# Rotary embedding of a fused transformer kernel: token-major rotation and transposes in place of two extra projections

### What does this kernel compute?

```python
def _xpos(x, downscale):              # x: (B, heads, 128, 16)
    ...
    sin_s = jnp.repeat(sin * scale, 2, axis=-1)
    cos_s = jnp.repeat(cos * scale, 2, axis=-1)
    x1, x2 = (x[..., ::2], x[..., 1::2])
    rot = jnp.stack((-x2, x1), axis=-1).reshape(x.shape)
    return x * cos_s + rot * sin_s
q = _xpos(einsum('bld,hde->bhle', query, W_Q), downscale=False)
k = _xpos(einsum('bld,hde->bhle', key, W_K), downscale=True)
sim = einsum('bhnd,bhsd->bhns', q, k) * decay_mask
...
x = x + xattn0(layernorm(x), ctx)     # a
x = x + ffn0(layernorm(x))            # b
x = x + xattn1(layernorm(x), ctx)     # c
x = x + ffn1(layernorm(x))            # d
```

### What was edited?

The two projections with swapped columns and their weights go. q and k are projected once, token-major (tokens on the partitions, both sequences' channels along the free axis). VectorE multiplies by the cosine table in one operation and by the sine table in two, each reading the neighbouring channel of a pair with a stride of two elements. GpSimd adds as before. TensorE then transposes the rotated q and k (four 128x128 blocks each) into two new ring items, q_T and k_T, and the high and low parts are split from these PSUM banks. On TensorE the transposes stand between the hidden blocks 0 and 1 of d, and hidden block 2 moves ahead of the first score. ScalarE and VectorE change the order of their work to match.

```diff
 AX_X = mybir.AxisListType.X
 
 
-AB_ITEMS = (["x_T", "ctx_T", "q", "q_rot", "k", "k_rot", "v"] + [f"score{p}" for p in range(PAIRS)]
+AB_ITEMS = (["x_T", "ctx_T", "q", "k", "v", "q_T", "k_T"] + [f"score{p}" for p in range(PAIRS)]
             + ["o_T0", "o_T1", "gate", "c_k", "y_T", "out", "x1_T", "c_v", "key", "recept", "mix"])
 CD_ITEMS = (["max_T"] + [f"score{p}" for p in range(PAIRS)] + ["o_T0", "o_T1", "y_T", "out", "x3_T"]
             + [f"hidden{i}" for i in range(NHC)])
...
             return ctx.enter_context(nc.semaphore(name))
 
 
-        names = ["a_q", "a_q_rot", "a_k", "a_k_rot", "a_v", "a_gate", "a_out",
-                 "b_r", "b_k", "b_v", "c_q", "c_k", "c_v", "c_out"]
+        names = ["a_q", "a_k", "a_v", "a_gate", "a_out", "b_r", "b_k", "b_v", "c_q", "c_k", "c_v", "c_out"]
         W = {n: (sb(f"{n}_hi", [P, NC, D], F32R), sb(f"{n}_lo", [P, NC, D], F32R)) for n in names}
         W["d_gate"] = (sb("d_gate_hi", [P, NC, HID], F32R), sb("d_gate_lo", [P, NC, HID], F32R))
         W["d_up"] = (sb("d_up_hi", [P, NC, HID], F32R), sb("d_up_lo", [P, NC, HID], F32R))
         W["d_down"] = (sb("d_down_hi", [P, NHC, D], F32R), sb("d_down_lo", [P, NHC, D], F32R))
         decay = sb("decay", [P, H, P])
-        rope = sb("rope", [P, 4, P])
+        rope = sb("rope", [P, 4, HD])
         ident = sb("ident", [P, P])
         ident_bf = sb("ident_bf", [P, P], BF16)
         sel = sb("sel", [P, PAIRS + 1, P], BF16)
...
                 if r_ab.reused(u, "q"):
                     pe.wait_ge(*r_ab.free(u, "q"))
                 pe.wait_ge(*S["a_x_hi"].after(u))
-                channel_major(bank, (("a_q", 0), ("a_q", P)), AB.x_hi)
+                token_major(bank, "a_q", AB.x_hi)
                 pe.wait_ge(*r_ab.read(u, "x_T"))
-                ins = channel_major_lo(bank, (("a_q", 0), ("a_q", P)), AB.x_lo)
+                ins = token_major_lo(bank, "a_q", AB.x_lo)
                 ins.then_inc(r_ab.filled("q"), 1)
-
-            def a_q_rot(u):
-                bank = r_ab.bank("q_rot")
-                if r_ab.reused(u, "q_rot"):
-                    pe.wait_ge(*r_ab.free(u, "q_rot"))
-                channel_major(bank, (("a_q_rot", 0), ("a_q_rot", P)), AB.x_hi)
-                ins = channel_major_lo(bank, (("a_q_rot", 0), ("a_q_rot", P)), AB.x_lo)
-                ins.then_inc(r_ab.filled("q_rot"), 1)
 
             def a_k(u):
                 bank = r_ab.bank("k")
                 if r_ab.reused(u, "k"):
                     pe.wait_ge(*r_ab.free(u, "k"))
                 pe.wait_ge(*S["a_c_hi"].after(u))
-                channel_major(bank, (("a_k", 0), ("a_k", P)), c_hi)
+                token_major(bank, "a_k", c_hi)
                 pe.wait_ge(*r_ab.read(u, "ctx_T"))
-                ins = channel_major_lo(bank, (("a_k", 0), ("a_k", P)), c_lo)
+                ins = token_major_lo(bank, "a_k", c_lo)
                 ins.then_inc(r_ab.filled("k"), 1)
 
-            def a_k_rot(u):
-                bank = r_ab.bank("k_rot")
-                if r_ab.reused(u, "k_rot"):
-                    pe.wait_ge(*r_ab.free(u, "k_rot"))
-                channel_major(bank, (("a_k_rot", 0), ("a_k_rot", P)), c_hi)
-                ins = channel_major_lo(bank, (("a_k_rot", 0), ("a_k_rot", P)), c_lo)
-                ins.then_inc(r_ab.filled("k_rot"), 1)
+            def a_q_T(u):
+                bank = r_ab.bank("q_T")
+                if r_ab.reused(u, "q_T"):
+                    pe.wait_ge(*r_ab.free(u, "q_T"))
+                pe.wait_ge(*S["a_qk"].after(u, 1))
+                transposes(bank, AB.qk[:, 0, :]).then_inc(r_ab.filled("q_T"), 1)
+
+            def a_k_T(u):
+                bank = r_ab.bank("k_T")
+                if r_ab.reused(u, "k_T"):
+                    pe.wait_ge(*r_ab.free(u, "k_T"))
+                pe.wait_ge(*S["a_qk"].after(u, 2))
+                transposes(bank, AB.qk[:, 1, :]).then_inc(r_ab.filled("k_T"), 1)
 
             def a_score(u, p):
                 bank = r_ab.bank(f"score{p}")
...
                 scores(AB, bank, p)
                 if p == 0:
                     pe.wait_ge(*S["a_qv_lo"].after(u))
-                    pe.wait_ge(*S["a_k_lo"].after(u))
+                    pe.wait_ge(*r_ab.read(u, "q_T"))
+                    pe.wait_ge(*r_ab.read(u, "k_T"))
                 ins = scores_lo(AB, bank, p, True)
                 ins.then_inc(r_ab.filled(f"score{p}"), 1)
 
...
                 ab, c, d = u is not None, j is not None, i is not None
                 if ab:
                     a_q(u)
-                    a_q_rot(u)
                     a_k(u)
-                    a_k_rot(u)
                 if d:
                     x3_T(i)
                 if ab:
                     a_v(u)
                 if d:
                     d_hidden(i, 0)
+                if ab:
+                    a_q_T(u)
+                    a_k_T(u)
+                if d:
                     d_hidden(i, 1)
+                    d_hidden(i, 2)
                 for p in range(PAIRS):
                     if ab:
                         a_score(u, p)
                     if ab and p > 0:
                         a_attend(u, p - 1)
                     if d and p == 0:
-                        d_hidden(i, 2)
                         d_down(i, 0)
                     if c and p == 1:
                         c_x_T(j)
...
 
             def a_qv_high(u):
 
-                act.wait_ge(*S["a_qk"].after(u, 1))
+                bank = r_ab.bank("q_T")
+                act.wait_ge(*r_ab.full(u, "q_T"))
                 for par in range(2):
-                    by_parity(AB.qv_hi, AB.qk[:, 0, :], par).then_inc(S["a_qv_hi"].sem, 1)
+                    by_parity(AB.qv_hi, bank[:], par).then_inc(S["a_qv_hi"].sem, 1)
 
             def qv_high(j):
                 act.wait_ge(*S["c_q_hi"].after(j))
...
                 act.activation(flat(AB.p[:, 1]), AB.t2[:], ACT.Tanh, scale=0.5).then_inc(S["a_th"].sem, 1)
 
             def a_k_hi(u):
-                act.wait_ge(*S["a_qk"].after(u, 2))
-                act.activation(flat(AB.k_hi), AB.qk[:, 1, :], ACT.Copy).then_inc(S["a_k_hi"].sem, 1)
+                bank = r_ab.bank("k_T")
+                act.wait_ge(*r_ab.full(u, "k_T"))
+                act.activation(flat(AB.k_hi), bank[:], ACT.Copy).then_inc(S["a_k_hi"].sem, 1)
 
             def osb(ch, n, it, half_):
                 act.wait_ge(*S[n + "_pv"].after(it, 4 * half_ + 4))
...
                 if d:
                     x_hi(r_cd, i, "x3_T", CD.x_hi, "d_x_hi")
                 if ab:
+                    values(u)
+                if d:
+                    d_th(i, 0)
+                if ab:
                     a_qv_high(u)
-                if ab:
                     a_k_hi(u)
                 if d:
-                    d_th(i, 0)
                     d_h_hi(i, 0)
-                if ab:
-                    values(u)
                 if ab and not later(u):
                     for k in range(4):
                         d_weight_hi(k)
...
                 dve.wait_ge(*S[sig].after(it))
                 dve.tensor_tensor(lo, bank[:], raw(hi), ALU.subtract).then_inc(ring.drained(item), 1)
 
-            def table(i):
-                return rope[:, i:i + 1, :].broadcast_to([P, 2 * GS, P])
+            def table(i, turn):
+
+                return rope[:, i:i + 1, turn:HD:2].broadcast_to([P, GS * H, HD // 2])
 
             def rows(x):
                 return x.rearrange("p (a t) -> p a t", t=P)
+
+            def by_head(x):
+                return x.rearrange("p (h e) -> p h e", e=HD)
 
 
             def a_gate(u):
...
 
             def a_rotate(u, i):
 
-                item = ("q", "q_rot", "k", "k_rot")[i]
+                item = ("q", "k")[i]
                 bank = r_ab.bank(item)
                 dve.wait_ge(*r_ab.full(u, item))
-                dve.tensor_tensor(rows(products[i]), rows(bank[:]), table(i), ALU.mult).then_inc(r_ab.drained(item), 1)
+                dve.tensor_tensor(by_head(products[2 * i]), by_head(bank[:]),
+                                  rope[:, 2 * i:2 * i + 1, :].broadcast_to([P, GS * H, HD]), ALU.mult).then_inc(S["a_cos"].sem, 1)
+                for turn in range(2):
+                    ins = dve.tensor_tensor(by_head(products[2 * i + 1])[:, :, turn:HD:2], by_head(bank[:])[:, :, 1 - turn:HD:2],
+                                            table(2 * i + 1, turn), ALU.mult)
+                ins.then_inc(r_ab.drained(item), 1)
 
             def a_qv_low(u):
+                bank = r_ab.bank("q_T")
+                dve.wait_ge(*S["a_qv_hi"].after(u))
                 for par in range(2):
-                    dve.wait_ge(*S["a_qv_hi"].after(u, par + 1))
-                    dve.scalar_tensor_tensor(AB.qv_lo[:].rearrange("p c s a t -> p (c s) a t")[:, :, par, :],
-                                             rows(AB.qk[:, 0, :]), cols[:, COL["even"] + par:COL["even"] + par + 1],
```

(36 more changed lines are left out.)

### Where does the old version spend its time?

The page is one execution under the profiler, slowest core; times in us unless marked ns, Lnnn a source line. Parts: engine busy times, 40 slices in busy tenths (PEclk is TensorE's granted clock), DMA queues, the critical chain, the costliest instruction groups (busy, mean ns, idle before and its releaser), DMA issues.

```text
span 2680.0 us, 52308 instructions
## 1 busy us (share of the span) xinstructions
PE 2567.4 (96%) x19074; PEld 2095.0 (78%) x19074; DVE 1509.5 (56%) x3023; ACT 1037.6 (39%) x2107; POOL 777.8 (29%) x1492
## 2 busy tenths in 40 slices
PE   5799999999999999999999999999999999999987
PEld 4677788887778887778887778888778888778865
DVE  5455556555556565556565556566556565556541
ACT  3143434344434343434344333344343344343332
POOL 4232223232233232232233232233232233233221
PEclk8688989999989998989999989999899999899986
DMA  4000000000000000000000000000000000000000
GB/s 136 17 1 13 12 12 7 4 12 12 12 12 12 0 12 12 12 12 12 0 12 12 12 12 12 0 12 12 12 12 12 0 12 12 12 12 12 5 1 8
DMA packets 33549, 34.16 MB, mean 13 GB/s; under 512 B 2192, under 2 KB 33008, under 8 KB 33392
## 3 DMA queue, kind: packets, MB, share of 16 engines
q1 hardware_dynamic: 33520, 33.76, 4.0%
HBM read 25.37 MB, written 8.39 MB: 13 GB/s over the span
## 4 chain that ended last, share of the span: by engine, by line
PE 82%; POOL 7%; issue 6%; DVE 4%; ACT 1%; POOLq 0%; DMA 0%; DVEq 0%; ACTq 0%
PE cd_ring L370 8%; PE ab_ring L386 7%; PE ab_o L435 6%; PE cd_o L435 6%; PE cd_o L653 5%; PE ab_ring L416 4%; PE ab_ring L370 4%; PE cd_ring L377 4%; PE cd_ring L416 4%; PE cd_o L654 3%; PE ab_ring L393 3%; PE cd_o L755 3%; PE cd_ring L686 3%; PE ab_ring L403 3%; PE ab_ring L422 2%
## 5 line engine op out<-in xcount | busy, mean ns | idle before, releaser
L1017 ACT ACTIVATE cd_p<-cd_ring,kcols 128x256 f32<-128x256 f32 x512 | 261.4, 561 | 291.9 <-PE cd_ring L686 288.1
L1606 POOL TENSOR_TENSOR cd_qv_lo<-cd_t,cd_qv_hi 128x256 fp32r<-128x256 f32 x192 | 141.3, 743 | 662.1 <-ACT cd_qv_hi L1031 662.1
L1309 DVE TENSOR_REDUCE mx<-cd_o 128x4 f32<-128x512 f32 x256 | 176.6, 690 | 226.4 <-PE cd_o L654 225.9
L1214 DVE TENSOR_TENSOR ab_p<-ab_ring,decay 128x512 f32<-128x512 f32 x256 | 175.9, 688 | 93.6 <-PE ab_ring L424 89.3
L653 PE MATMUL cd_o<-cd_y,q_hi 32*128 32x256 f32 x512 | 208.9, 408 | 7.4 <-DVE mx L1309 3.4
L1340 DVE SCALAR_TENSOR_TENSOR cd_t<-cd_t,cd_ring 128x256 f32<-128x256 f32 x192 | 80.5, 419 | 224.2 <-ACT cd_t L1024 224.2
L435 PE MATMUL ab_o<-ab_p,ab_v 128*32 128x128 f32 x2048 | 181.6, 304 | 0.6 <-DVE ab_p L1214 0.6
L1550 POOL TENSOR_SCALAR cd_negmean<-cd_mv 128x2 f32<-128x2 f32 x64 | 12.3, 193 | 561.6 <-DVE cd_mv L1153 558.8
L653 PEld LDWEIGHTS cd_o<-cd_y,q_hi 32*128 32x128 f32 x512 | 100.2, 196 | 89.4 <-issue 29.2
L435 PE MATMUL cd_o<-cd_p,cd_v 128*32 128x128 f32 x2048 | 165.5, 307 | 0.1
L931 ACT ACTIVATE ab_qk<-ab_o 128x512 f32<-128x512 f32 x64 | 38.3, 599 | 311.5 <-PE ab_o L435 311.5
(11 more groups left out here) (299 smaller groups left out, 7380.3 us busy)
## 6 DMA issues: line engine op xcount, KB each, us to landing
xin<-in_x SPq DMA_DIRECT2D x32, 256.0 KB, 2.8
cin<-in_ctx SPq DMA_DIRECT2D x32, 256.0 KB, 2.9
out_x<-cd_p SPq DMA_DIRECT2D x32, 256.0 KB, 2.2
decay<-in_decay SPq DMA_DIRECT2D x1, 1024.0 KB, 7.0
bias<-in_bias SPq DMA_DIRECT2D x1, 512.0 KB, 4.0
ab_p<-in_sel SPq DMA_DIRECT2D x1, 512.0 KB, 4.7
cd_p<-in_d_gate SPq DMA_DIRECT2D x2, 256.0 KB, 3.9
cd_t<-in_d_up SPq DMA_DIRECT2D x2, 256.0 KB, 3.6
```

The source lines that it names most:

```text
L1017: ins = act.activation(flat(CD.p[:, p % 2, s]), bank[:, s * 256:(s + 1) * 256], ACT.Exp, bias=kcols[:, s, 1:2], scale=kcols[:, s, 0:1])
L1214: dve.tensor_tensor(AB.p[:, p % 2].rearrange("k s a q -> k s (a q)"), bank[:].rearrange("k (s n) -> k s n", s=GS), decay[:, 2 * p:2 * p + ...
L1309: dve.tensor_reduce(mx[:, p, :, :].rearrange("q s a -> q (s a)"), bank[:].rearrange("q (a k) -> q a k", k=P), AX_X, ALU.max).then_inc(r_ea ...
L1606: pool.tensor_tensor(flat(CD.qv_lo[:, i % 2, 0]), CD.t2[:, half_], raw(flat(CD.qv_hi[:, i % 2, 0])), ALU.subtract).then_inc(S["d_h_lo"].se ...
```

### How long did it take before?

| what | value |
|---|---|
| time, median of 3 | 2678.86 us (2677.67 to 2679.11) |
| profiled execution: span, first to last instruction, the one time it has | 2680.0 us |
| TensorE (PE) busy | 2567.4 us, 96% |
| VectorE (DVE) busy | 1509.5 us, 56% |
| ScalarE (ACT) busy | 1037.6 us, 39% |
| GpSimd (POOL) busy | 777.8 us, 29% |
| mean granted TensorE clock | 0.918 |
| VectorE operation of 128x256 from PSUM (L1340), mean of 192 | 419 ns |
| step of the loop (start of a_q's matmuls to the next) | about 80 us |

### Faster or slower?

Change in run time: +6.0%.

With the change the kernel takes 2838.22 us (median of 4 runs, 2835.08 to 2842.45). The kernel before took 2678.27 us beside it, a ratio of 1.0598 with a 95% interval of 1.0576 to 1.0621. It is 160 us slower, though TensorE has 18,562 matmuls instead of 19,074.

A forecast was written before the change was run, and what follows sets the result against it. TensorE, 96% busy, was taken to bound the loop, but x3_T to be set by VectorE and GpSimd. 30 steps x (1.7 + 0.3 + 2.5) = 135 us, less about 5: 2679 + 130 = 2809 us, range 2725 to 2855.

The forecast's parts named there:

- Removed work comes back as a wait: Ahead of x3_T, set by VectorE and GpSimd: TensorE is free 2.82 us earlier, the wait grows from 0.32 to about 4.0 us.
- x3_T itself starts later: At block d's statistics on VectorE: two more half-size multiplies, each about 0.42 us, start x3_T about 0.84 us later.
- Work added behind: On TensorE behind x3_T: nothing is removed and eight transposes add 0.87 us; by TensorE's work alone a step is 1.95 us shorter.
- 0.3 us for the longer chain: Rotate, transpose, split and score: the longer chain, also holding the ring's banks, adds some 0.3 us per step.
- The clock: Behind the x3_T wait: TensorE falls to 1.2 GHz as after y_T, losing 3.4 us there; 2.5 us per step taken.
- 5 us of preparation: Outside the steps: two weights fewer to prepare give back about 5 us in all.

### Why was the prediction right, and where its size was off?

**Main cause.** The removed work was not on the path that sets the end. A step of the changed kernel has 2.33 us less work on TensorE, but 4.04 us more idle time and 3.75 us more loss from a low clock (TensorE's busy time x (1 - granted clock)), 5.45 us in all. The idle time is nearly all the wait for block d's normalised rows, ahead of their transposes x3_T: 3.76 us, where it was 0.32.

**Removed work comes back as a wait: right, and shown alone.** The forecast was that the 24 removed matmuls stand ahead of x3_T, which VectorE and GpSimd set and not TensorE. With the two projections left out of the old kernel and nothing added, work fell by 2.79 us per step, idle time rose by 2.80, and that kernel took 2668.1 us, where the kernel before took 2682.32 beside it. The wait ahead of x3_T was forecast at about 4.0 us in the changed kernel and is 3.76.

**x3_T itself starts later: right, a little smaller.** The forecast was 0.84 us, for two more half-size multiplies ahead of the statistics. It is 0.68 us: the two hold the statistics back by 0.66 us together. With the statistics ahead of all three of q's multiplies the idle time fell by 1.29 us per step, and the kernel took 2818.08 us instead of 2838.22, about half of what 1.3 us in each of 30 steps would give. The Trainium skill, page "TensorE: Matmul & The Clock Gate", in the section "Architectural detail: the array is 16× 32×32, not 1× 128×128", calls VectorE's queue strictly first in, first out; the trace agrees: the statistics' input was written at 1282.86 us, and they began at 1284.23, behind the three multiplies in front of them.

**Work added behind: right, as far as it can be told.** Eight transposes were put at 0.87 us, and the net work was forecast to fall by 1.95 us. It fell by 2.33 us if all that a low clock costs is counted as busy time x (1 - granted clock), and by about 1.8 us with the correction given under the sum.

**0.3 us for the longer chain: too small, and in another place.** It was forecast at the first scores, behind rotation, transposes and splits. In the loop's middle TensorE does not wait there. The delay shows at the early transposes of block c, 19.4 us in all and 0.6 us per step, since VectorE's statistics for block c come behind the splits, which now wait for the transposes. The old kernel without the two projections, and with as long a wait at x3_T, has no wait at this place.

**The clock: the term that was mis-sized.** The forecast put 2.5 us per step for a low spell behind the long wait, by the one behind the wait ahead of the transposes y_T. That was a weak pattern: TensorE waits 0.68 us for y_T in every step of the kernel before, and the spell comes in 15 of 20. There is a spell behind the long wait in every step of the changed kernel, and it costs 1.7 us. It is absent from the old kernel without the two projections, with a wait of 3.1 us, and there in all 20 steps looked at when VectorE does one more multiply first and the wait is 3.7 us. It vanishes when the wait is filled with 28 redundant matmuls, which made the changed kernel 125 us faster (2712.87 us). The Trainium skill, on the page "TensorE: Matmul & The Clock Gate" in the section "HAM oscillation — how this bites in real kernels", describes a wait, there for a DMA, that comes back with every tile and lowers the clock each time; the trace agrees, with 0.57 of full clock in the 4 us behind x3_T. The length of the wait does not decide by itself, though: with the projection of v ahead of x3_T the wait was only 2.05 us, and a spell of 6.8 us began at x3_T in all 20 steps of the profiled execution. What the forecast left out is that the clock's cost in other stages moves as well. The changed kernel has two later low spells in every step, some 31 and 52 us behind x3_T, each 6.8 us long and costing 3.4 us, where the kernel before has 1.4 such spells per step. That is the other 2 us of the 3.75. So 2.5 us was too much for the spell that was forecast (1.7 us), and nothing was put for the later ones (2.0 us); that the two misses partly cancel is luck.

**The sum.** Forecast: 1.7 + 0.3 + 2.5 = 4.5 us per step, 30 steps, less 5 us of preparation, 2809 us. Measured: 5.45 us per step, less 5.4 us up to the first x3_T, 158 us between the two profiled executions. Of the 29 us between forecast and result, the clock's term is +37 (3.75 instead of 2.5 us, 30 times) and the rest of the sum -9 (1.70 instead of 2.0 us). This charges the clock too much. A spell that costs 3.4 us by busy time x (1 - granted clock) lengthens a step of the kernel before by 2.8 to 3.0 us. With that factor, an estimate, the clock's term is 3.2 us and the net work 1.8 us less, and the 29 us are about +21 for the clock and +8 for the rest.

**What stays open.** Why the later stages fall into the low clock more often. With the statistics ahead of q's multiplies and the projection of v ahead of x3_T, the wait at x3_T and the spell behind it are gone, yet the clock costs 7.78 us per step and the kernel takes 2763.72 us. With the statistics moved alone the wait is 2.5 us, and twelve of twenty steps have no spell at x3_T but one of 13.7 us from 28 us behind it on, so that they take 85.4 us as before. With a wait of 3.7 us but the old form of rotation, without transposes and without the new order, the clock costs 5.16 us per step; with the changed kernel's wait filled by redundant matmuls it costs 2.87. It follows neither the wait nor the new form alone, and which instructions or which spacing of them decide was not tried.

### What carries over to other kernels?

Before work is taken off the busiest engine, look for the next place behind it where that engine waits, even for 0.3 us: the saving ends there, and whatever the change puts in front of the other engine's part of that wait is paid in full. When such a wait grows to some microseconds, look at the granted clock behind it and price it from a spell in the same trace. Then allow for more, as spells elsewhere in the step may come or go; a kernel with a waiting TensorE can even be made faster by giving TensorE redundant work, as this one was by 125 us, though it stayed 1.2% slower than the kernel before.

### What did the runs show of the hardware?

The clock falls to 1.2 GHz in a stage in which TensorE waits for nothing. Two stretches of the kernel before, both from 28 us behind x3_T on, where the same instructions run; TensorE is busy throughout in both, and only one of them has the low clock:

```profile
...
694.00:702.00 8.00, 8.00 (x42) 5.48 (x42) 2.48 (x5) 1.18 (x3) 0.00 (x0) 0.57 0.00 0
1253.70:1261.70 8.00, 8.00 (x60) 6.06 (x60) 3.21 (x6) 2.56 (x7) 0.74 (x1) 1.00 0.00 0
...
```

A spell that costs 3.4 us by busy time x (1 - granted clock) lengthens its step by 2.8 to 3.0 us. The spacing of ScalarE's reads of x3_T in the kernel before shows it, 78.58, 81.59 and 78.79 us; only the middle step has two spells, the others one:

```profile
...
665.98 0.60 ACT L888 ACTIVATE cd_x_hi<-cd_ring 128x512 fp32r<-128x512 f32 x1 [7.46 <-PE cd_ring L403]
...
744.56 0.60 ACT L888 ACTIVATE cd_x_hi<-cd_ring 128x512 fp32r<-128x512 f32 x1 [7.45 <-PE cd_ring L403]
...
826.15 0.60 ACT L888 ACTIVATE cd_x_hi<-cd_ring 128x512 fp32r<-128x512 f32 x1 [7.46 <-PE cd_ring L403]
...
904.94 0.60 ACT L888 ACTIVATE cd_x_hi<-cd_ring 128x512 fp32r<-128x512 f32 x1 [7.49 <-PE cd_ring L403]
...
```

In the changed kernel all the steps in the loop's middle have the same three spells and the same 85.3 us, where the kernel before goes between 78.6 or 78.8 and 81.6. The length of the wait ahead of x3_T does not order the spells at x3_T: 2.05 us had a spell in all 20 steps, 2.5 us in four, 3.1 us in none and 3.7 us in all. And with the projection of v ahead of x3_T one program took 2733.02 us at a mean clock of 0.918 and 2861.66 at 0.858: of two orders of the same work, a difference of some per cent may be the clock's and not the order's.
